# One root for layer norm and rms before the feed forward, and a reordered end of the last two tiles

**Profiler page.** How to read it: one execution, slowest core, us unless ns; L and a number is a source line. 1 busy time by engine, 2 the same in 40 slices (tenths; PEclk the granted TensorE clock), 3 DMA queues, 4 the chain that set the end, 5 groups by cost and what they waited for, 6 DMA issues and landing times.

```text
span 354.6 us, 14288 instructions
## 1 busy us (share of the span) xinstructions
PE 322.7 (91%) x5988; PEld 273.5 (77%) x5988; DVE 278.3 (78%) x581; ACT 161.5 (46%) x359; POOL 173.9 (49%) x224
## 2 busy tenths in 40 slices
PE   8988998889899986799999999999999999998771
PEld 8777877767777555789888988988898898887550
DVE  1599876777775444889999999989998999997854
ACT  1554353344353665343364356336436534633341
POOL 1354444344425077255556566555655755464532
PEclk9999999999999999989999999999999999999896
DMA  4440633533431115451232133023213302321000
GB/s 129 135 104 10 187 110 108 162 95 113 144 93 33 59 46 118 106 138 39 54 91 61 35 91 92 21 72 91 61 35 91 82 18 71 76 53 27 16 18 30
DMA packets 21809, 27.61 MB, mean 78 GB/s; under 512 B 7473, under 2 KB 17265, under 8 KB 21745
## 3 DMA queue, kind: packets, MB, share of 16 engines
q1 hardware_dynamic: 21312, 26.61, 28.5%
q10 hardware_dynamic: 432, 0.08, 0.1%
HBM read 12.53 MB, written 4.19 MB: 47 GB/s over the span
## 4 chain that ended last, share of the span: by engine, by line
PE 74%; issue 9%; DVE 6%; DMA 5%; POOL 3%; ACT 2%; SPq 0%; POOLq 0%; DVEq 0%; ACTq 0%
PE bank L953 16%; PE bank L1031 16%; PE quad L974 10%; PE bank L775 6%; PE quad L988 4%; PE quad L1004 4%; DMA xall<-x 3%; PE bank L940 3%; PE quad L810 2%; PE bank L791 2%; PE quad L826 2%; PE bank L837 2%; PE bank L767 2%; POOL sd L292 1%; PE quad L875 1%
## 5 line engine op out<-in xcount | busy, mean ns | idle before, releaser
L299 POOL TENSOR_TENSOR pn<-pe,ri 128x512 f32<-128x512 f32 (+1 forms) x32 | 46.4, 1449 | 57.3 <-DVE ri L1186 57.3
L292 POOL TENSOR_TENSOR sd<-sm,mx 128x512 f32<-128x512 f32 (+1 forms) x32 | 46.4, 1450 | 47.5 <-DVE mx L1178 47.5
L1031 PE MATMUL bank<-wvo,ctxo 128*128 128x256 f32 x256 | 62.7, 393 | 1.9 <-ACT ctxo L658 1.6
L1031 PEld LDWEIGHTS bank<-wvo,ctxo 128*128 128x128 f32 x256 | 47.3, 194 | 8.4 <-ACT ctxo L658 2.3
L974 PE MATMUL quad<-kall,qq 64*64 64x64 f32 x2048 | 35.4, 225 | 5.5 <-issue 5.5
L974 PEld LDWEIGHTS quad<-kall,qq 64*64 64x64 f32 x2048 | 33.0, 140 | 7.7 <-issue 6.1
L679 ACT ACTIVATE hsq<-late 128x256 f32<-128x256 f32 x16 | 6.7, 418 | 66.7 <-DVE late L1165 66.7
L775 PE MATMUL bank<-xt,wqkv 128*128 128x128 f32 x256 | 32.8, 281 | 1.5 <-issue 0.9
L953 PE MATMUL bank<-qct,wq_latent 96*128 96x128 f32 x256 | 34.0, 276 | 0.0
L1182 DVE TENSOR_REDUCE rs<-pe 128x16 f32<-128x512 f32 (+2 forms) x33 | 30.2, 915 | 4.1 <-ACT pe L559 3.8
L775 PEld LDWEIGHTS bank<-xt,wqkv 128*128 128x128 f32 x256 | 29.8, 191 | 3.2 <-ACT xt L547 1.0
(11 more groups left out here) (125 smaller groups left out, 613.9 us busy)
## 6 DMA issues: line engine op xcount, KB each, us to landing
q_sw<-q_sin SPq DMA_DIRECT2D x64, 128.0 KB, 2.3
xall<-x SPq DMA_DIRECT2D x16, 128.0 KB
x_dram<-x SPq DMA_DIRECT2D x16, 128.0 KB
qq<-w_o SPq DMA_DIRECT2D x4, 512.0 KB, 5.2
xall<-x_dram SPq DMA_DIRECT2D x16, 128.0 KB, 2.3
out<-res SPq DMA_DIRECT2D x16, 128.0 KB, 2.1
kall<-kall SPq DMA_DIRECT2D x8, 128.0 KB, 2.3
wqkv<-w_qkv_t SPq DMA_DIRECT2D x3, 256.0 KB, 5.4
```

The source lines that it names most:

```text
L292: eng.tensor_tensor(heads_in(sd, p, width, half), heads_in(sm, p, width, half), mx[:, p, some, None].to_broadcast([P, some.stop - some.sta ...
L299: eng.tensor_tensor(heads_in(pn, p, width, half), heads_in(pe, p, width, half), ri[:, p, some, None].to_broadcast([P, some.stop - some.sta ...
L1031: final = eng.matmul(b_y, ctxo[:, p, h, :], wvo[:, h, :], start=h == 0, stop=h == HP - 1)
```

**Timings so far.**

| what | value |
|---|---|
| time, median of 3 runs | 356.0 us (355.66 to 356.88) |
| the profiled execution's own time | 356.51 us |
| its span | 354.6 us |
| mean granted TensorE clock | 0.981 |
| busy, share of the span | PE 91%, VectorE 78%, GpSimd 49%, ScalarE 46% |
| chain that ended last, by engine | PE 74%, issue 9%, DVE 6%, DMA 5%, POOL 3%, ACT 2% |
| scores of the last tile end, projection of tile 14 ends | 326.7 us, 336.7 us |
| output of the last tile added | 352.0 to 352.4 us |

**Computes.**

```python
def _layernorm(x, axis=-1, eps=1e-05):
    return (x - m) / jnp.sqrt(v + eps)          # m, v: mean and variance of the row

def _L0_ffn_ref(x, weight, bias):               # EPS = 1e-8, QB = 127
    rms = jnp.sqrt(jnp.mean(x * x, axis=-1, keepdims=True) + EPS)
    xn = x / rms
    gamma = jnp.mean(jnp.abs(weight), axis=-1, keepdims=True)
    w_ternary = jnp.clip(jnp.round(weight / (gamma + EPS)), -1.0, 1.0)
    x_scale = jnp.max(jnp.abs(xn), axis=-1, keepdims=True) / QB
    x_q = jnp.clip(jnp.round(xn / (x_scale + EPS)), -QB, QB)
    out = jnp.einsum('bsk,nk->bsn', x_q, w_ternary)
    return out * gamma[:, 0] * x_scale + bias

x = x + _L0_xattn_ref(_layernorm(x), ...)
x = x + _L0_ffn_ref(_layernorm(x), ...)
```

**Patch.** The feed forward's rms is folded into the root of the layer norm: the root is taken of the variance plus 1e-13 (the two epsilons multiplied), and the squares, their mean, the second root and the scaling are gone. Quantising works on the standardised row itself. At the end of the second sweep, the contexts of tile 14 are written to two other banks and no longer wait for the mask of tile 15; six small products are put before tile 14's projection; that projection is cut in three, around the turnings (transposes) of tile 15's probabilities; tile 13's turning and feed forward are moved behind parts of tile 15's context and projection; and VectorE, not GpSimd, adds the bias of tile 15 and the result of tile 14.

```diff
-        bank = [ctx.enter_context(nc.psum_tensor(f"bank{i}", [P, 512], F32)) for i in range(4)]
+        banks = ctx.enter_context(nc.psum_tensor("banks", [P, 4, 512], F32))
+        bank = [banks[:, i, :] for i in range(4)]
...
+        def context_bank(t, odd):
+            return bank[odd] if t == NT - 2 else quad[:, 2 + odd, :]
...
 GpSimd
+            eng.memset(rms_eps[:, :], LN_EPS * Q_EPS).then_inc(fills, 1)
...
-            def inverse_rms(t, p):
-                need(eng, c_xq, t - 1)
-                eng.wait_ge(c_vq, t + 1)
-                eng.tensor_tensor(rq[:, p, :], vq[:, p, :], neg_half[:, :], ALU.pow).then_inc(c_rq, 1)
...
-                    inverse_root(i - 2, p, c_mean, mv3, ve3, c_var, rstd3, c_rstd)
+                    inverse_root(i - 2, p, c_mean, mv3, ve3, c_var, rstd3, c_rstd, rms_eps)
...
-                    inverse_rms(i - 2, p)
...
-                    biased(i - 2, p)
-                if live(i - 3) and not last(i - 3):
+                    if not last(i - 2):
+                        biased(i - 2, p)
+                if live(i - 3) and i < NT + 1:
                     add_feed_forward(i - 3, 1 - p)
...
 ScalarE
-            def squares(t, p):
-                eng.activation(hsq[:, p, :], h3[:, p, :], ACT.Square, accum_out=ssq[:, p, :]).then_inc(c_ssq, 1)
-                eng.activation(vq[:, p, :], ssq[:, p, :], ACT.Copy, scale=1.0 / E, bias=Q_EPS).then_inc(c_vq, 1)
-            def scaled(t, p):
-                eng.activation(hc[:, p, :], h3[:, p, :], ACT.Copy, scale=rq[:, p, :]).then_inc(c_scaled, 1)
...
                     contexts_of(i - 1, 1 - p, 0)
                     contexts_of(i - 1, 1 - p, 1)
-                    squares(i - 2, p)
-                    scaled(i - 2, p)
+                    x_q_t(i - 3, 1 - p)
                     x_q_t(i - 2, p)
...
 TensorE, weigh_b
-                eng.wait_ge(b_masked, masks_of(t + 1))
+                if t < NT - 2:
+                    eng.wait_ge(b_masked, t + 2)
...
 TensorE, step_end
                     weigh_b(i - 1, 1 - p)
+                    for n in range(6):
+                        eng.matmul(quad[:, n % 2, 0:P], ones[:, :], ones[:, :], start=True, stop=True)
                     project_b(i - 1, 1 - p, range(HP // 2))
-                    project_b(i - 1, 1 - p, range(HP // 2, HP))
-                    turn_quantised(i - 2, p)
                 if last(i - 1):
                     turn_p(i - 1, 1 - p, 0)
+                    project_b(i - 2, p, (4, 5))
                     turn_p(i - 1, 1 - p, 1)
-                    feed_forward(i - 3, 1 - p)
+                    project_b(i - 2, p, (6, 7))
                     weigh_half(i - 1, 1 - p, 0)
                     weigh_half(i - 1, 1 - p, 1)
+                    turn_quantised(i - 3, 1 - p)
                     project_b(i - 1, 1 - p, range(HP // 2))
+                    feed_forward(i - 3, 1 - p)
                     project_b(i - 1, 1 - p, range(HP // 2, HP))
...
 VectorE, quantise
-                eng.wait_ge(c_rq, t + 1)
-                eng.tensor_scalar(xs[:, p, :], mh[:, p, :], rq[:, p, :], 1.0 / QB, ALU.mult, ALU.mult).then_inc(c_scale, 1)
+                eng.tensor_scalar(xs[:, p, :], mh[:, p, :], 1.0 / QB, None, ALU.mult).then_inc(c_scale, 1)
...
-                eng.wait_ge(c_scaled, t + 1)
-                eng.tensor_scalar(hr[:, p, :], hc[:, p, :], xsr[:, p, :], QB, ALU.mult, ALU.min).then_inc(c_scale, 1)
+                eng.tensor_scalar(hr[:, p, :], h3[:, p, :], xsr[:, p, :], QB, ALU.mult, ALU.min).then_inc(c_scale, 1)
...
 VectorE, step_end
+                if last(i - 2):
+                    biased(i - 2, p)
                 if live(i - 2):
-                    standardise(i - 2, p, x2[:, p, :], mv3, rstd3, h3, c_rstd, c_ssq, i - 3, c_h)
+                    standardise(i - 2, p, x2[:, p, :], mv3, rstd3, h3, c_rstd, None, 0, c_h)
...
                     finish(i - 3, 1 - p)
-                if last(i - 3):
+                if live(i - 3) and i >= NT + 1:
                     result(i - 3, 1 - p)
```

More of the change, by code:

```diff
@@ L103, in decoder_layer @@
         ln_eps = sb("ln_eps", [P, 1])
+        rms_eps = sb("rms_eps", [P, 1])
         causal = sb("causal", [P, L])
@@ L189, in decoder_layer @@
         rstd3 = sb("rstd3", [P, 2, 1])
-        hsq = sb("hsq", [P, 2, E])
-        ssq = sb("ssq", [P, 2, 1])
         mh = sb("mh", [P, 2, 1])
-        vq = sb("vq", [P, 2, 1])
-        rq = sb("rq", [P, 2, 1])
         xs = sb("xs", [P, 2, 1])
@@ L197, in decoder_layer @@
         xsr = sb("xsr", [P, 2, 1])
-        fq = sb("fq", [P, 2, 1])
         hr = sb("hr", [P, 2, E])
@@ L243, in decoder_layer @@
         b_pt_ps, b_pt, b_c_ps, b_c, b_y_ps = (sem(s) for s in ("b_pt_ps", "b_pt", "b_c_ps", "b_c", "b_y_ps"))
[L244 to L247, removed]
+        c_x2, c_x2b, c_stat, c_mean, c_var, c_rstd, c_h, c_mh = (sem(s) for s in (
+            "c_x2", "c_x2b", "c_stat", "c_mean", "c_var", "c_rstd", "c_h", "c_mh"))
+        c_scale, c_rounded, c_xq = (sem(s) for s in ("c_scale", "c_rounded", "c_xq"))
         c_t_ps, c_t, c_y_ps, c_ffs, c_out = (sem(s) for s in ("c_t_ps", "c_t", "c_y_ps", "c_ffs", "c_out"))
@@ L400, in store_out @@
             def store_out(t, p):
-                if last(t):
-                    eng.wait_ge(end_out, 1)
+                if t >= NT - 2:
+                    eng.wait_ge(end_out, t - NT + 3)
                 else:
@@ L445, in _, with inverse_root @@
             eng.memset(ln_eps[:, :], LN_EPS).then_inc(fills, 1)
-            eng.wait_ge(fills, 3)
-            def inverse_root(t, p, mean, mvt, vet, var, rt, done):
+            eng.memset(rms_eps[:, :], LN_EPS * Q_EPS).then_inc(fills, 1)
+            eng.wait_ge(fills, 4)
+            def inverse_root(t, p, mean, mvt, vet, var, rt, done, eps=ln_eps):
                 eng.wait_ge(mean, t + 1)
-                eng.tensor_tensor(vet[:, p, :], mvt[:, p, 1:2], ln_eps[:, :], ALU.add).then_inc(var, 1)
+                eng.tensor_tensor(vet[:, p, :], mvt[:, p, 1:2], eps[:, :], ALU.add).then_inc(var, 1)
                 eng.wait_ge(var, t + 1)
@@ L658, in contexts @@
                 eng.activation(ctxo[:, p, :, :].rearrange("p (h odd) t -> p odd h t", odd=2),
-                               quad[:, 2:4, :].rearrange("p odd (h t) -> p odd h t", h=4), ACT.Copy).then_inc(b_c, 1)
+                               (banks[:, 0:2, :] if t == NT - 2 else quad[:, 2:4, :]).rearrange("p odd (h t) -> p odd h t", h=4), ACT.Copy).then_inc(b_c, 1)
             def contexts_of(t, p, half):
@@ L674, in queries_latent_out @@
                 eng.activation(qq[:, p, 0, 4 * g:4 * g + 4, :].rearrange("p h t -> p (h t)"), bank[g][:, :], ACT.Copy).then_inc(b_q_lat, 1)
-            def squares(t, p):
-                eng.wait_ge(c_h, t + 1)
-                need(eng, c_vq, t - 1)
-                eng.activation(hsq[:, p, :], h3[:, p, :], ACT.Square, accum_out=ssq[:, p, :]).then_inc(c_ssq, 1)
-                eng.wait_ge(c_ssq, t + 1)
-                need(eng, c_rq, t - 1)
-                eng.activation(vq[:, p, :], ssq[:, p, :], ACT.Copy, scale=1.0 / E, bias=Q_EPS).then_inc(c_vq, 1)
-            def scaled(t, p):
-                eng.wait_ge(c_rq, t + 1)
-                need(eng, c_xq, t - 1)
-                eng.activation(hc[:, p, :], h3[:, p, :], ACT.Copy, scale=rq[:, p, :]).then_inc(c_scaled, 1)
             def x_q_t(t, p):
@@ L699, in step_end @@
                     exps(i, p, N, CROSS_SCALE, b_diff, b_norm, b_exp, 0)
-                    squares(i - 2, p)
                     contexts(i - 1, 1 - p)
                     exps(i, p, N, CROSS_SCALE, end_diff, b_norm, b_exp, 1)
-                    scaled(i - 2, p)
-                    x_q_t(i - 2, p)
                 if last(i - 1):
@@ L725, in step_b @@
                     key_rows_out(3)
-                if live(i - 2):
-                    squares(i - 2, p)
                 if live(i - 1):
@@ L1003, in weigh_b @@
                         for s in range(2):
-                            final = eng.matmul(quad[rows[s ^ odd], 2 + odd, :].rearrange("p (h b q) -> p h b q", h=4, b=BPT)[:, :, b, :],
+                            final = eng.matmul(context_bank(t, odd)[rows[s ^ odd], :].rearrange("p (h b q) -> p h b q", h=4, b=BPT)[:, :, b, :],
                                               kvn[rows[s], t, b, :], pv[rows[s], :, odd, N * b:N * b + N], start=True, stop=True)
@@ L1012, in weigh_half @@
                     eng.wait_ge(b_masked, masks_of(t))
+                else:
+                    eng.wait_ge(b_c, t)
                 pv = pt[:, p, 512 * half:512 * half + 512].rearrange("p (h odd q) -> p h odd q", odd=2, q=P)
@@ L1314, in finish, with biased @@
                 eng.scalar_tensor_tensor(ffs[:, p, :], c_yp, xs[:, p, :], gamma_b[:, :], ALU.mult, ALU.mult).then_inc(c_ffs, 1)
+            def biased(t, p):
+                eng.wait_ge(c_x2, t + 1)
+                need(eng, c_out, t - 1)
```

(1 more changed line is left out.)

**Effect.** The edit cost 0.6% of the run time.

The kernel became slower: 358.19 us against 356.02 us (medians of 20 runs each), ratio 1.006, 95% interval 1.0035 to 1.0085. The profiled executions took 357.56 and 356.51 us.

The account below looks back on a forecast made before the run. TensorE was taken to set the pace between tiles and VectorE the end. Gains of 1.8 + 0.8 + 0.5 - 0.5, with 0.1 from the steady part, made 2.7 us: 356.0 becomes 353.3 us, range 352.3 to 355.1.

Parts of the forecast that it names:

- the first: Between tiles: TensorE sets the pace, so work taken off ScalarE and GpSimd is off the path; at most 0.2 us gained.
- Tile 14's projection: Near the end: it ends near 335.7 instead of 336.7 us, and tile 15's residual starts 1.8 us earlier.
- the shortfall that was named: At the end: TensorE's clock falls all the same, giving back up to 1.5 us of the gain.
- Tile 15's chain: Largest value to first scaling 0.8 us less, rounding step 0.5 less; adding tile 14's result and its finish cost 0.5.
- The rival that was named: Last two projections: gaps between cut pieces pull the clock down, some 3 us plus 1 us of waits, 357.3 us; chance 0.05.

**Why the prediction was wrong.**

Forecast were 353.3 us, faster by 2.7 us; measured were 358.19 us, slower by 2.2 us than the 356.02 us before. The main cause of the measured outcome: GpSimd's addition of the bias now starts just ahead of VectorE's standardising of the same tile and holds it up. The standardising takes 0.82 instead of 0.41 us in nearly every tile, and the twelve full tiles ahead of the end take 153.73 instead of 149.46 us. Two runs show it from both sides. With GpSimd made to wait until the row is standardised, and all else of the change kept, those tiles took 149.17 us and the kernel 0.992 of the time before (0.988 to 0.996). With the bias addition alone moved forward in the kernel before, they took 153.44 us and the kernel 1.011 of it (1.005 to 1.017).

**The step that failed** was the first: what ScalarE and GpSimd lose between the tiles (squares, mean, scaling, second root) is off the path, so that the steady part gives at most 0.2 us and costs nothing. It lost 4.27 us instead. That less work on engines with idle time gains nothing was right. But the second root was also what made GpSimd wait 1.5 us in every tile, for ScalarE's mean of squares, and this wait kept its bias addition clear of VectorE. The prediction priced the work that went and did not ask where the work behind it would land. It also named TensorE as what sets the pace and left out how full VectorE was, 11.73 us busy in most tiles' 12.40. In the run that moved the bias addition alone, 0.41 us more on VectorE lengthened the period by 0.28 us, so it had about 0.13 us of room. In the changed kernel the chain of waits between tiles is VectorE's, where it had been TensorE's.

The Trainium skill states the mechanism, in "SBUF — State Buffer", section "Who interferes with whom": VectorE and GpSimd share a pair of SBUF ports as an exclusive lock, the instruction that starts first holds it to its end, and `tensor_scalar` is among those that can take it while `tensor_reduce` is not. The traces agree in which instructions grew: the standardising and the rounding step, both tensor_scalar, and no reduction. They agree in the blocking too. The bias addition took 0.72 to 0.73 us where it started first and 0.88 to 0.89 where VectorE's standardising of an attention row had started 0.10 to 0.12 us ahead of it. And three instructions of VectorE caught behind one of GpSimd ended 0.15 to 0.16 us after its recorded end, however early they had been started: the standardising at 293.11 us behind the bias addition (292.95), and behind the subtraction of the row maximum a rounding step at 298.82 (298.67) and another at 324.76 (324.61), which was recorded as 1.20 us long where it takes 0.35 alone.

**Tile 14's projection** came out as forecast. It was to end near 335.7 us and VectorE to quantise tile 14 until about 341.9. The changed kernel starts tile 15's mask 3.91 us later than the kernel before; with that taken off, they ended at 335.64 and 341.70 us. The granted clock stayed at 1.00, its three pieces took 3.96 us instead of 5.11 for the whole, and the residual of tile 15 came 2.03 us earlier against that mask (forecast 1.8). That the six small products kept the clock up is not shown. Without them it fell to 0.50 in the one execution taken, and the end took 1.57 us longer, the size of the shortfall that was named (up to 1.5). But two runs with the order of the kernel before and no small products, the one with the bias moved forward and one with the norm's part alone, kept 1.00. So the 5.11 us from which the gain was reckoned were no fixed cost, and the good agreement of the size is in part luck. In the old order with the clock kept, the run with the bias moved forward, this projection ended 8.51 us after the start of tile 15's mask, against 8.87 us in the changed kernel and 9.90 in the kernel before, and the end took 24.91 us. Of the 2.75 us that the end gained, 0.74 so go with the clock, 1.53 with the norm's part, and 0.48 with the new order and the small products.

**Tile 15's chain**, from its largest value to its rounding, was right. From the largest value to the first scaling it takes 0.45 instead of 1.18 us (forecast 0.8 less, measured 0.73). The rounding step no longer has a GpSimd addition beside it and takes 0.35 instead of 0.85 us (forecast 0.5 less, measured 0.50). The result of tile 14 in front takes 0.43 us (forecast 0.42); with that tile's finish it delays the largest value by 0.57 us (forecast 0.5). In all the end is 2.75 us shorter, where the sum had 2.6 for it; the steady tiles lost 4.27 us against it.

**The rival that was named**, a clock pulled down by the gaps of the cut projection, did not happen. The way by which the kernel did become slower was not among those named.

**What to carry to other kernels.**

When a change takes a wait or an instruction off GpSimd, look at what stands behind it in GpSimd's list and lay it over VectorE's timeline: here 0.73 us of addition, moved 2.06 us nearer to the root ahead of it, doubled a 0.41 us instruction and cost more than the whole end of the kernel gained. A semaphore wait on the instruction that is to be kept clear put it right at no cost that was seen: one wait took tiles 2 to 14 from 153.73 to 149.17 us. And an engine at 95% in steady tiles (11.73 us busy in 12.40) can come to pace the kernel, even where the chain of waits shows another engine alone: at 11.80 us busy the period was still 12.40 us, but 0.41 us more in one instruction cost 0.28 us per tile.

**What the runs showed of the hardware.**

- A collision of VectorE and GpSimd shows as a longer record of the one that started later, not as a later start: VectorE's standardising 0.81 instead of 0.41 us behind a bias addition that kept its 0.72 us, and the bias addition 0.89 instead of 0.73 us where another standardising had started 0.10 us ahead of it.
- TensorE's clock near the end did not fall in every execution of the same order. Ahead of tile 14's projection TensorE had idled 1.59 us both in the kernel before and in the one with the bias moved forward; the clock was 0.50 in the first (eight heads 5.11 us) and 1.00 in the second (3.72 us). What decides between them was not tested.
- The same fall cost the end 0.74 us in the old order (25.65 against 24.91) and 1.57 us in the new one (24.47 against 22.90) in one execution of each. Why the new order loses more to it was not tested.
